# Couples 12 and 13 of a pairwise-interaction kernel, transposed by VectorE and ScalarE instead of TensorE

**Trace summary.** How to read it: one execution, slowest core, us unless ns; L and a number is a source line. 1 busy time by engine, 2 the same in 40 slices (tenths; PEclk the granted TensorE clock), 3 DMA queues, 4 the chain that set the end, 5 groups by cost and what they waited for, 6 DMA issues and landing times.

```text
span 189.2 us, 4106 instructions; the slowest of 8 cores (187.0 to 189.2 us)
## 1 busy us (share of the span) xinstructions
PE 184.5 (98%) x1458; PEld 114.3 (60%) x1458; DVE 132.9 (70%) x135; ACT 48.8 (26%) x146; POOL 94.6 (50%) x130
## 2 busy tenths in 40 slices
PE   6899999999999999999999999999999999999995
PEld 5366665665456655666555666555576655587682
DVE  1599568766796678868789887879978778950000
ACT  3799310100000001008080431807117000010032
POOL 3798888898888898888899800000000000000000
PEclk9999999999999999999999999999999999999999
DMA  4995137334534266668744432343322210000000
GB/s 67 254 246 194 21 91 223 81 81 130 130 87 121 76 185 175 199 133 249 243 127 122 105 103 77 94 114 111 94 76 93 75 59 0 0 0 3 0 0 0
DMA packets 12255, 20.06 MB, mean 106 GB/s; under 512 B 2639, under 2 KB 2784, under 8 KB 12236
## 3 DMA queue, kind: packets, MB, share of 16 engines
q1 hardware_dynamic: 9874, 17.57, 30.9%
q0 software_dynamic: 2048, 2.10, 7.0%
q10 hardware_dynamic: 314, 0.14, 0.4%
HBM read 19.80 MB, written 0.00 MB: 105 GB/s over the span
## 4 chain that ended last, share of the span: by engine, by line
PE 95%; DMA 2%; ACT 1%; issue 0%; ACTq 0%
PE T L508 50%; PE z L522 24%; PE T L470 8%; PE T L547 7%; PE turn L484 2%; DMA looked_ids_sb<-looked_ids 2%; PE T L588 2%; PE T L557 1%; PE z L529 1%; ACT ids_as_floats L358 1%; PE T L564 0%; PE T L594 0%; PE z L534 0%; ACT h L392 0%; ACT y_sb L395 0%
## 5 line engine op out<-in xcount | busy, mean ns | idle before, releaser
L441 DVE TENSOR_TENSOR prod<-T,pT 128x1024 f32<-128x1024 f32 x100 | 116.0, 1215 | 29.7 <-PE T L508 29.5
L508 PE MATMUL T<-pT,w 64*128 64x256 f32 x800 | 97.4, 388 | 0.0
L508 PEld LDWEIGHTS T<-pT,w 64*128 64x128 f32 x800 | 74.3, 186 | 30.8 <-issue 24.8
L284 POOL DMA_INDIRECT stage<-tbl,idx x64 | 61.4, 960 | 12.7 <-POOL space L293 9.5
L522 PE MATMUL z<-prod,consts_sb 128*32 128x512 f32 x384 | 46.2, 598 | 0.0
L340 ACT COPY pT<-squares 32x64 f32<-32x64 f32 x96 | 23.2, 242 | 42.9 <-DVE squares L450 41.8
L293 POOL TENSOR_TENSOR space<-space 128x200 f32<-128x200 f32 x61 | 32.8, 537 | 1.1
L522 PEld LDWEIGHTS z<-prod,consts_sb 128*32 128x32 f32 x384 | 10.0, 109 | 22.3 <-issue 22.3
L409 DVE TENSOR_SCALAR onehot<-ids_everywhere,row_of_sb 125x512 f32<-125x512 f32 x24 | 13.9, 657 | 2.2 <-ACT ids_everywhere L304 2.2
L332 ACT COPY pT<-turn 128x256 f32<-128x256 f32 x10 | 3.7, 372 | 45.4 <-PE turn L484 45.4
L470 PE MATMUL T<-onehot,looked_tables 125*64 125x256 f32 x128 | 15.2, 401 | 0.0
(11 more groups left out here) (34 smaller groups left out, 25.8 us busy)
## 6 DMA issues: line engine op xcount, KB each, us to landing
w<-param SPq DMA_DIRECT2D x50, 256.0 KB, 2.8
looked_tables<-tbl SPq DMA_DIRECT2D x8, 224.0 KB
w_sb<-w SPq DMA_DIRECT2D x7, 256.0 KB, 3.9
stage<-tbl,idx POOLq DMA_INDIRECT x64, 3.4
w_sb<-w SPq DMA_DIRECT2D x1, 512.0 KB, 3.8
looked_tables<-tbl SPq DMA_DIRECT2D x8, 26.0 KB
consts_sb<-consts ACTq DMA_DIRECT2D x1, 111.0 KB
idx<-ids SPq DMA_DIRECT2D x1, 40.0 KB, 1.8
```

Source lines behind the costliest of these rows:

```text
L284: pool.indirect_dma_start(out=stage[:, n, c, x, :], out_offset=None, in_=tables[f][:, :], in_offset=bass.IndirectOffsetOnAxis(ap=idx[:, c, ...
L441: dve.tensor_tensor(prod[:, b % PROD_RING, half, :, :, :], T_slot(h).rearrange("p (t v n) -> p t v n", t=2, v=UNITS_PER_HALF), couples_of( ...
L508: mm = pe.matmul(T_slot(h)[:, UNIT * t + B * v:UNIT * t + B * (v + 1)], w[rows, b % W_RING, cols], pT[rows, couple, :], start=True, stop=True)
```

**Starting point.**

| | before |
|---|---|
| median of 3 runs | 191.53 us |
| lowest, highest | 190.56, 209.71 us |
| the profiled execution's own time | 190.97 us |
| its span (slowest core; all cores) | 189.2 us (187.0 to 189.2) |
| TensorE matmul busy | 184.5 us, 98% |
| VectorE busy | 132.9 us, 70% |
| ScalarE busy | 48.8 us, 26% |
| GpSimd busy | 94.6 us, 50% |
| chain that ended last: share of TensorE | 95% |
| chain: L508 bilinear, L522 reduce, L484 transposes | 50%, 24%, 2% |

**Reference program.**

```python
e = jnp.stack([tbl_0[ids[:, 0]], ..., tbl_39[ids[:, 39]]], axis=1)   # (2048, 40, 64)
p, q = e[:, rowidx], e[:, colidx]                                    # all pairs i < j
z = jnp.einsum('bie,fie,bif->bi', p, param, q)                       # param (64, 780, 64)
h = jnp.concatenate([z, dense_ctx], axis=1)
h = jnp.maximum(h @ W_top1 + b_top1, 0.0)
h = jnp.maximum(h @ W_top2 + b_top2, 0.0)
y = h @ W_top3
```

**Modification.** Couples 12 and 13 move from the first way of transposing to the second, so that eight couples go by it instead of six:

```diff
-BLOCKS_FROM, BLOCKS_LEAD, SQUARE = 14, 5, 32
+BLOCKS_FROM, BLOCKS_LEAD, SQUARE = 12, 5, 32
 BLOCKS_AFTER = {FIRST_HALF[F] - 1 - BLOCKS_LEAD: F for F in range(BLOCKS_FROM, COUPLES)}
 TURN_AFTER = {}
 for F in range(BLOCKS_FROM):
     TURN_AFTER.setdefault(max(-1, FIRST_HALF[F] - 1 - (EARLY_LEAD if F < LATE_FROM else LEAD)), []).append(F)
```

**Estimate beforehand.** TensorE was taken to bound the kernel where the change acts, its matmuls end to end from 62 to 82 us. From 190.97 us (profiled) and 191.53 us (median), less 0.74 us, it forecast 190.4 us, range 189.2 to 191.7 us.

**After the run.** The edit saved 0.66% of the run time.

The median fell from 190.89 us (20 runs) to 189.54 us (20 runs). The ratio is 0.9934, 95% interval 0.9915 to 0.9952: 190.89 x 0.0066 = 1.26 us less, between 0.92 and 1.62 us. Ratios and mean spans here leave out the slow runs, such as the one of 214.32 us, in which four cores had a granted clock of 0.87. The profiled execution took 189.65 us with a span of 188.1 us (cores 186.0 to 188.1).

The account below looks back on a forecast made before the run.

Parts of the forecast that it names:

- The price of a couple's transposes: In TensorE's chain, 62 to 82 us: two transposes of 0.37 us each leave, 0.74 us, all the change can win.
- VectorE and ScalarE had room for the new work: VectorE idles 1.46 us before products 26 to 29, its transpose costs 0.43 us; ScalarE, idle there, needs 4.05 us for 16 copies.
- The deadline of couple 12 in ScalarE's hands: ScalarE's copies ready at 71.4 us, half 33 on TensorE needs them at 71.8 us: 0.4 us to spare.
- The deadline of the gather: Couple 12's last DMA, issued at 61.17 us, lands by 66.7 us at the latest; VectorE reaches it at 66.87 us.
- the looser bound on GpSimd's gathers: On GpSimd: changes nothing, since each gather waits only for GpSimd's own spacing operation.
- The way to slower that the prediction named: Couple 12's gather lands 2.5 us after VectorE reaches it on the slowest core; TensorE stands about 2.1 us: 192.4 us.

**Why the prediction was right, and which of its terms were off.**

The main cause is the four transposes that left TensorE's stream. TensorE is the engine that the end waits for, its matmuls stand end to end, and each couple's two transposes stood among them. With them gone the time from the first to the last bilinear matmul fell from 143.0 to 142.2 us on the mean of the 8 cores, and the span of the fastest core from 186.9 to 186.05 us. Put back as matmuls whose output nobody reads, with everything else of the change kept, they brought both back: 143.1 us and 186.95 us.

- **The price of a couple's transposes was 0.41 us on the mean, not 0.37 us.** The prediction took 2 x 0.37 = 0.74 us from the chain and called it all that the change can win. The groups of four halves (32 bilinear matmuls) around them went from 4.22 to 3.86 us and from 4.22 to 3.76 us, 0.82 us together. The excess lies in couple 13's group alone: its bilinear matmuls took 2.79 + 1.06 = 3.85 us around the transposes and 3.76 us without them. In couple 12's group they took 3.85 us before and 3.86 us after. The engine that was named and the mechanism held; the term was 10% short. The Trainium skill, "TensorE: Matmul & The Clock Gate", Part 4: PE-mode transpose, gives about 275 ns for a 128x128 bf16 transpose in a kernel; here one of float32 took 272 to 330 ns in the trace of the kernel before. A pair takes less than two of these, 0.37 us of the chain, as the two overlap (from the start of the first to the end of the second 0.44 us).
- **That VectorE and ScalarE had room for the new work held.** Leaving out VectorE's two transposes and ScalarE's 32 copies left the bilinear time where it was, 142.1 against 142.2 us. VectorE's 0.43 us falls into idle time; it still waited 0.66 us for TensorE before its next products. The Trainium skill, "VectorE: DVE Perf Modes", The three transpose paths, says that this engine transposes only blocks of 32x32, each by itself; this kernel agrees with it: after each transpose, 16 copies by ScalarE, 4.05 us in all, put the blocks of one couple in place.
- **The deadline of couple 12 in ScalarE's hands held, with less to spare than forecast.** The prediction counted that ScalarE's last copy would end 0.4 us before the first half of TensorE that needs couple 12. Transposed one half later, 1.16 us, the couple made TensorE wait 1.0 us, so about 0.16 us was there. What the count left out is the 0.14 us from the last copy's end to TensorE's first matmul, beside a half that starts about 0.1 us sooner than it was taken to: by the prediction's count 71.8 - 68.9 = 2.9 us after its group of four, by an estimate from the group time without transposes (three quarters of 3.76 us) 2.8 us after it.
- **The deadline of the gather held; the prediction had checked it on the slowest core alone.** VectorE must not come to couple 12 before its last gather has landed. The prediction took the longest landing in the slowest core's trace, 4.6 us, from the end of the issue, and found it in time by less than 0.2 us. In the kernel after, VectorE came to the couple 5.1 us after the issue on the slowest core (61.48 to 66.54 us), but 3.0 to 3.3 us after it on the four cores that start early, where a landing of 4.6 us would have been waited for. The landings were shorter: with VectorE two halves early, where it did wait, its transpose began 2.4 to 2.8 us after the issue on the 8 cores. So the early cores had an estimated 0.2 to 0.8 us to spare, and since the prediction's reasoning did not cover them, that the deadline held there was luck. They also have room before they decide the time: their spans are 186.0 to 186.3 us, the slowest is 188.1 us. The way to slower that the prediction named, a gather that VectorE has to wait for, exists: with the transpose two halves early VectorE waited 1.7 to 2.9 us, and the ratio to the kernel before was 1.0037 (1.0011 to 1.0062).
- **That the looser bound on GpSimd's gathers changes nothing held.** Alone it gave a ratio of 1.0003 (0.9966 to 1.0040).
- **The time came out lower than forecast: 189.54 us against 190.4 us, inside the range of 189.2 to 191.7 us.** Part is the base: the forecast started between 190.97 us (the profiled execution) and 191.53 us (a median of three), and over 20 runs the median of before was 190.89 us. The other part is the gain: the ratio gives 1.26 us (0.92 to 1.62 us), more than the 0.74 us that the prediction called all there is. Of it 0.8 us is shown in TensorE's stream. The other 0.46 us is not explained; with the transposes put back the ratio was still 0.9966 (0.9938 to 0.9995). The cores start their bilinear matmuls anywhere from 21.7 to 24.1 us before and from 21.5 to 23.8 us after, in code that the change does not touch, and the slowest core decides the time; the kernel before timed against itself had an interval of 0.32%, or 0.6 us, to either side. The spread of the starts may account for it; that it does was not shown.

**What to carry to other kernels.**

Where one engine's work stands end to end in the chain, moving an instruction off it wins its piece of the chain, however small it is, and sometimes a little of its neighbours' time (here 0.36 and 0.46 us for pieces of 0.37 us each), as long as the engines that take it over meet every deadline. Count the deadlines from the trace one by one, up to the waiting engine's first instruction and not only to the supplier's last, and on the earliest core as well as on the slowest. To learn how much room there is, move the work one step later or earlier: here 1.16 us later cost 1.0 us.

**What the runs showed of the hardware.**

A group of four halves (32 matmuls) whose last half is the first to need a new couple took 3.86 us instead of 3.76 us, even when the couple had been in place long before (3.86 us as well with the squares of couples 12 and 13 left out). In the kernel after these are the groups that end with halves 33, 45 and 85; where an earlier half of the group is the first to need one (39, 52, 60, 68, 76), the group took 3.75 to 3.76 us. So 0.10 us goes there without any lateness of the supplier; why, no run here showed.

The early cores suffered most when VectorE's transpose of couple 12 was set two halves earlier: the two cores that began their bilinear matmuls at 21.8 us took 144.9 and 144.2 us for them, those that began at 23.1 to 23.6 us 142.7 to 143.9 us. GpSimd sends its gathers at a pace of its own, one every 1.67 us, so a core whose TensorE starts sooner comes to the same landing sooner and waits longer: VectorE waited 2.3 and 2.9 us on those two cores and 1.7 to 2.2 us on the others.
